# Cross attention: scores in row groups, probabilities transposed in halves of 64 tokens

## What was changed

The scores of "xa" take 32 rows per matmul instead of 128 (rows 32f to 32f+32 hold the four heads of that matmul). Those of "a2" become four matmuls of 64 rows and two heads' keys (154 columns) instead of two of 128 rows and 308 columns, with the two row halves writing to different banks; the heads of "a2" thus stand in another order in PSUM, which the values' index `k` follows. Each transpose of 128 tokens becomes two of 64 tokens, on rows 0 to 63 and 64 to 127, each into a bank of its own. ScalarE's copy moves the same elements in another layout. All numbers of `PLAN` and `LEAN` are new (their 152 lines are left out but for a few), and with them the order of all work and the bank assignment.

```diff
 PLAN = {
-    "a1.d.dve": 0.95, "a1.e.act": 0.57, "a1.g.0.pool": 1.35, "a1.g.1.pool": 2.03, "a1.g.2.pool": 1.09,
...
+    "a1.d.dve": 0.21, "a1.e.act": 0.19, "a1.g.0.pool": 0.83, "a1.g.1.pool": 1.24, "a1.g.2.pool": 0.93,
...
 LEAN = {
...
@@ -609,7 +609,7 @@
             return flat[b][:, at_col:at_col + 8 * CK].rearrange("p (h t) -> p h t", h=8)
 
         def xpT(b, h):
-            return wide_v[b][0:CK, 2 * h:2 * h + 2, :].rearrange("p k (h t) -> p (k h) t", t=P)
+            return wide_v[b][0:CK, 2 * h:2 * h + 2, :].rearrange("p k (h t) -> p k h t", t=64)
 
         def half(h):
             return slice(TH * h, TH * h + TH)
@@ -965,16 +965,27 @@
                     def scores(n):
                         i, hf = 2 * h + n // 2, n % 2
                         ps, full = room("XS", t, h, n)
-                        for k in range(2):
-                            f = 2 * hf + k
-                            m = mm(ps[:, k, 0:HG * CK], wide_q[b][:, 0 if t == "xa" else f, tok(i)], xk_wide[b][:, f].rearrange("p h t -> p (h t)"), start=True, stop=True)
+                        if t == "xa":
+                            for k in range(2):
+                                f = 2 * hf + k
+                                r = slice(DH * f, DH * f + DH)
+                                m = mm(ps[:, k, 0:HG * CK], wide_q[b][r, 0, tok(i)], xk_wide[b][r, f].rearrange("p h t -> p (h t)"), start=True, stop=True)
+                        else:
+
+                            for e in range(2):
+                                f = 2 * hf + e
+                                for k in range(2):
+                                    r = slice(2 * DH * k, 2 * DH * k + 2 * DH)
+                                    m = mm(ps[:, k, 2 * CK * e:2 * CK * e + 2 * CK], wide_q[b][r, f, tok(i)], xk_wide[b][r, f, 2 * k:2 * k + 2].rearrange("p h t -> p (h t)"), start=True, stop=True)
                         m.then_inc(*full)
 
                     def turns(n):
                         pe.wait_ge(*at("xprobs", t, h, n))
                         ps, full = room("XT", t, h, n)
-                        for k in range(8):
-                            m = pe.transpose(ps[0:CK, k // 4, (k % 4) * P:(k % 4 + 1) * P], xp(b, h, n)[:, k, :], ident[:, :])
+                        for e in range(8):
+                            for k in range(2):
+                                r = slice(64 * k, 64 * k + 64)
+                                m = pe.transpose(ps[0:CK, k, 64 * e:64 * e + 64], xp(b, h, n)[r, e, :], ident[r, r])
                         m.then_inc(*full)
 
                     def values(n):
@@ -988,11 +999,13 @@
                         if hf == 0:
                             x_out[:] = room("XO", t, h, n // 2)
                         ps, full = x_out
-                        for k in range(8):
-                            f, g = 2 * hf + k // 4, k % 4
+                        for q in range(2 * HG):
+                            e, g = divmod(q, HG)
+                            f = 2 * hf + e
                             hd = HG * f + g
+                            k = HG * e + g if t == "xa" else HG * (g // 2) + 2 * e + g % 2
                             m = mm(ps[DH * g:DH * g + DH, tok(f)], xv[t][b][:, DH * hd:DH * hd + DH],
-                                   xpT(b, h)[:, k, :], start=True, stop=True, tile_position=(0, DH * g))
+                                   xpT(b, h)[:, :, k, :], start=True, stop=True, tile_position=(0, DH * g))
                         if hf:
                             m.then_inc(*full)
                         else:
@@ -1397,7 +1410,7 @@
                                     act.wait_ge(*at("x_first_half", t, h, w - 1))
                                 else:
                                     act.wait_ge(*filled("XO", t, h, w // 2 - 1))
-                            A(xpT(b, h), ps[0:CK].rearrange("p n (h s) -> p (n h) s", h=4), ACT.Copy).then_inc(*free)
+                            A(xpT(b, h), ps[0:CK].rearrange("p n (h s) -> p n h s", s=64), ACT.Copy).then_inc(*free)
                             yield t, "e", h, w
                         if n < X_UNITS:
                             act.wait_ge(*emptied("XS", t, h, n))
```

More of the change, by code:

```diff
@@ L49 @@
 PLAN = {
[13 rows of a table removed]
[L63 to L82, removed]
@@ L83 @@
-    "xa.x.act": 0.88, "xa_norm.act": 0.17, "xa_norm.dve": 0.34, "xa_norm.pe": 0.08, "xa_out.dve": 0.64,
-    "xa_out.pe": 1.08, "xa_out.pool": 0.24, "xa_q.act": 0.48, "xa_q.pe": 0.79, "y_a1.pool": 0.9,
-    "y_a2.pool": 0.24, "y_b1.pool": 0.69, "y_b2.pool": 2.67, "y_xa.pool": 1.26,
[13 rows of a table added]
+    "ck_xa.pe": 0.5, "ck_xa.pool": 0.95, "ctx_norm.act": 1, "ctx_norm.dve": 0.34, "ctx_norm.pe": 0.26,
+    "ctx_stats.dve": 0.81, "ctx_stats.pool": 0.9, "ffn.dve": 2.5, "ffn.pe": 1.22, "ffn.pool": 0.71,
+    "ffn_hid.act": 0.83, "ffn_hid.pe": 1, "ffn_norm.act": 0.33, "ffn_norm.dve": 0.45, "ffn_norm.pe": 0.12,
@@ new lines @@
+    "gla.c.dve": 1.79, "gla.g.pe": 2.41, "gla.q.pool": 0.64, "gla.s.pe": 3.09, "gla.u.dve": 1.79,
+    "gla_exp.act": 2.25, "gla_in.act": 0.65, "gla_in.dve": 1.73, "gla_in.pe": 3.06, "gla_log.act": 1.15,
+    "gla_log.dve": 0.76, "gla_norm.act": 0.22, "gla_norm.dve": 0.23, "gla_norm.pe": 0.08, "gla_out.dve": 1.24,
+    "gla_out.pe": 0.75, "gla_out.pool": 1.09, "gla_ready.dve": 3.29, "gla_rms.act": 1.93, "gla_rms.dve": 1.63,
+    "gla_rms.pe": 0.91, "gla_soft.act": 1.27, "gla_sq.act": 0.55, "gla_sq.dve": 1.03, "gla_sq.pe": 0.65,
@@ new lines @@
+    "gla_sum.act": 0.94, "in_norm.act": 0.17, "in_norm.dve": 0.92, "in_norm.pe": 0.81, "in_stats.dve": 0.8,
+    "in_stats.pool": 0.47, "keys_a2.pool": 2.19, "keys_xa.pool": 2.65, "ln1_norm.dve": 2.68,
+    "ln1_norm.pool": 0.84, "ln1_pre.dve": 0.82, "ln2_norm.dve": 1.17, "ln2_norm.pool": 0.29,
+    "ln2_pre.dve": 0.93, "mix_kv.act": 0.7, "mix_kv.pe": 1.52, "mix_norm.act": 0.48, "mix_norm.dve": 0.6,
+    "mix_norm.pe": 0.53, "mix_scan.dve": 1.46, "mixed.dve": 1.5, "mixed.pe": 1.27, "mixed.pool": 0.71,
@@ new lines @@
+    "moe_gates.dve": 1.23, "moe_gates_fm.act": 0.24, "moe_gates_fm.pe": 0.3, "moe_hid.act": 1.1,
+    "moe_hid.pe": 1.62, "moe_mix.dve": 0.7, "moe_mix.pe": 0.43, "moe_norm.act": 0.14, "moe_norm.dve": 0.85,
+    "moe_norm.pe": 0.35, "moe_out.dve": 0.47, "moe_out.pe": 5.08, "moe_rnorm.pool": 0.38,
+    "moe_route.pe": 0.32, "moe_top.act": 0.05, "moe_top.dve": 1.17, "prep.act": 0.18, "prep.dve": 1.02,
+    "prep.pool": 1.07, "prep_c.dve": 0.23, "prep_w.act": 0.44, "prep_w.pe": 1.69, "shift.dve": 2.41,
@@ L86 @@
+    "shift.pe": 1.54, "shift.pool": 0.4, "ungated.pool": 0.61, "xa.e.act": 0.95, "xa.m.dve": 2.27,
+    "xa.o.act": 0.36, "xa.p.pool": 1.12, "xa.r.dve": 0.89, "xa.s.pe": 1.47, "xa.t.pe": 1.1, "xa.v.pe": 0.26,
+    "xa.x.act": 0.77, "xa_norm.act": 0.13, "xa_norm.dve": 0.43, "xa_norm.pe": 0.39, "xa_out.dve": 2.42,
+    "xa_out.pe": 1.87, "xa_out.pool": 1.13, "xa_q.act": 0.28, "xa_q.pe": 1.31, "y_a1.pool": 0.85,
+    "y_a2.pool": 0.29, "y_b1.pool": 1.24, "y_b2.pool": 1.65, "y_xa.pool": 1.16,
 }
 LEAN = {
[13 rows of a table removed]
@@ L102 @@
[L102 to L120, removed]
-    "xa.e.act": 0.36, "xa.m.dve": 0.15, "xa.o.act": 0.15, "xa.p.pool": -0.66, "xa.r.dve": -0.64,
-    "xa.s.pe": -0.78, "xa.t.pe": -0.84, "xa.v.pe": -0.58, "xa.x.act": -0.18, "xa_norm.act": 0.52,
@@ L123 @@
-    "xa_norm.dve": -1, "xa_norm.pe": 0.38, "xa_out.dve": 0.6, "xa_out.pe": 0.52, "xa_out.pool": -1,
-    "xa_q.act": -0.63, "xa_q.pe": -0.57, "y_a1.pool": 0.83, "y_a2.pool": -0.61, "y_b1.pool": 0.4,
-    "y_b2.pool": -0.23, "y_xa.pool": 0.8,
[13 rows of a table added]
+    "ck_a2.pe": -0.18, "ck_xa.act": 0.73, "ck_xa.pe": -0.27, "ck_xa.pool": 0.33, "ctx_norm.act": 0.11,
+    "ctx_norm.dve": -0.4, "ctx_norm.pe": 0.45, "ctx_stats.dve": 1, "ctx_stats.pool": 0.63, "ffn.dve": 0.75,
+    "ffn.pool": -1, "ffn_hid.act": 0.75, "ffn_hid.pe": -0.65, "ffn_norm.act": -0.14, "ffn_norm.dve": 0.09,
@@ new lines @@
+    "ffn_norm.pe": -0.54, "gla.c.dve": 0.66, "gla.g.pe": -0.42, "gla.q.pool": -0.91, "gla.s.pe": 0.36,
+    "gla.u.dve": 0.8, "gla_exp.act": -0.74, "gla_in.act": -0.2, "gla_in.dve": 0.6, "gla_in.pe": -0.96,
+    "gla_log.act": 0.37, "gla_log.dve": -0.2, "gla_norm.act": -0.23, "gla_norm.dve": 0.13,
+    "gla_norm.pe": -0.05, "gla_out.dve": 0.66, "gla_out.pe": -0.37, "gla_out.pool": -0.2,
+    "gla_ready.dve": -0.16, "gla_rms.act": -0.77, "gla_rms.dve": 1, "gla_rms.pe": 0.73, "gla_soft.act": -0.29,
@@ new lines @@
+    "gla_sq.act": -0.6, "gla_sq.dve": -0.2, "gla_sq.pe": -0.66, "gla_sum.act": 1, "in_norm.act": 1,
+    "in_norm.dve": -0.29, "in_norm.pe": 0.71, "in_stats.dve": -1, "in_stats.pool": -0.26,
+    "keys_a2.pool": -0.25, "keys_xa.pool": 0.93, "ln1_norm.dve": -0.65, "ln1_norm.pool": -0.61,
+    "ln1_pre.dve": -0.73, "ln2_norm.dve": -0.15, "ln2_norm.pool": 0.26, "ln2_pre.dve": -0.96,
+    "mix_kv.act": 0.72, "mix_kv.pe": 0.78, "mix_norm.act": 0.04, "mix_norm.dve": 0.29, "mix_norm.pe": 0.25,
```

(11 more changed lines are left out.)

## What the kernel has to compute

```python
# first layer ("a2"): D = 32; wq, wk, wv per head; without a mask
q = einsum('bsc,hcd->bhsd', xn, wq);  k = einsum('btc,hcd->bhtd', yn, wk);  v = ...
a = softmax(einsum('bhsd,bhtd->bhst', q, k) * D ** (-0.5), axis=-1)
o = einsum('bhst,bhtd->bhsd', a, v)
# second layer ("xa"): D_K = 8, with biases
scores = einsum('bhqd,bhkd->bhqk', qh, kh) / sqrt(8)
out = einsum('bhqk,bhkd->bhqd', softmax(scores, axis=-1), vh)
```

## Baseline

| | |
|---|---|
| time, median of 3 runs | 947.69 us (946.41 to 952.13) |
| the profiled execution, time | 944.86 us |
| its span | 943.1 us |
| mean granted TensorE clock | 0.962 |
| TensorE matmul busy | 825.2 us (87%) |
| VectorE busy | 717.5 us (76%) |
| ScalarE busy | 575.4 us (61%) |
| GpSimd busy | 439.3 us (47%) |

### Profiler output for the unedited kernel

How to read it: one execution, slowest core, us unless ns; L and a number is a source line. 1 busy time by engine, 2 the same in 40 slices (tenths; PEclk the granted TensorE clock), 3 DMA queues, 4 the chain that set the end, 5 groups by cost and what they waited for, 6 DMA issues and landing times.

```text
span 943.1 us, 17002 instructions
## 1 busy us (share of the span) xinstructions
PE 825.2 (87%) x6194; PEld 543.0 (58%) x6194; DVE 717.5 (76%) x1704; ACT 575.4 (61%) x1180; POOL 439.3 (47%) x453
## 2 busy tenths in 40 slices
PE   1699997999999978789987999898999998877998
PEld 0445564655877732467863445565677774335776
DVE  3877876987787589787778788678878757979763
ACT  0348866886657553456643879596855756444672
POOL 4346554764553225553333566456655420555420
PEclk9889998999999999899986999998999999999998
DMA  7610000000000000000000000000000000000000
GB/s 102 145 34 1 1 2 1 2 1 2 1 1 1 1 1 0 1 1 1 7 18 0 1 2 1 1 2 1 2 2 1 1 1 1 0 1 1 2 7 17
DMA packets 30733, 8.69 MB, mean 9 GB/s; under 512 B 20451, under 2 KB 30267, under 8 KB 30651
## 3 DMA queue, kind: packets, MB, share of 16 engines
q1 hardware_dynamic: 25904, 7.23, 3.7%
q10 hardware_dynamic: 4747, 0.37, 0.4%
HBM read 6.55 MB, written 1.05 MB: 8 GB/s over the span
## 4 chain that ended last, share of the span: by engine, by line
PE 50%; DVE 29%; ACT 9%; issue 7%; POOL 4%; SPq 1%; DMA 0%; DVEq 0%; POOLq 0%; ACTq 0%
PE psum L800 7%; PE psum L808 6%; PE psum L951 5%; PE psum L970 4%; DVE nmax L1524 4%; PE psum L939 4%; ACT room_p L1270 4%; DVE scratch L1704 3%; DVE sm L1699 3%; PE psum L977 3%; PE psum L821 3%; DVE wide_k L1621 2%; DVE stat L1651 2%; DVE sm L1708 2%; PE psum L785 2%
## 5 line engine op out<-in xcount | busy, mean ns | idle before, releaser
L1920 POOL TENSOR_TENSOR room_p<-room_p,rrec 128x1024 f32<-128x1024 f32 (+3 forms) x128 | 159.4, 1253 | 101.8 <-DVE rrec L1528 101.3
L1270 ACT ACTIVATE room_p<-psum,nmax 128x512 f32<-128x512 f32 x256 | 173.4, 705 | 14.5 <-DVE nmax L1524 14.3
L1524 DVE TENSOR_REDUCE nmax<-psum 128x2 f32<-128x1024 f32 x128 | 153.9, 1209 | 25.5 <-PE psum L800 25.5
L1961 POOL TENSOR_TENSOR rstd<-var_eps,minus_half 128x2 f32<-128x2 f32 x96 | 67.5, 703 | 179.4 <-DVE var_eps L1662 166.5
L1979 POOL TENSOR_TENSOR scratch<-scratch,sm 128x616 f32<-128x616 f32 x64 | 78.1, 1229 | 104.2 <-DVE sm L1710 104.2
L800 PE MATMUL psum<-wide_k,wide_q 32*128 32x512 f32 x512 | 106.8, 644 | 16.2 <-DVE scratch L1540 8.1
L808 PEld LDWEIGHTS psum<-ident,room_p 128*128 128x128 f32 x640 | 70.3, 143 | 47.1 <-issue 30.8
L808 PE MATMUL psum<-ident,room_p 128*128 128x128 f32 x640 | 86.4, 282 | 2.8 <-DVE room_p L1540 2.6
L970 PE MATMUL psum<-wide_k,wide_q 128*128 128x308 f32 x256 | 80.2, 445 | 4.6 <-ACT wide_q L1466 2.2
L1400 ACT ACTIVATE wide_v<-psum 77x1024 f32<-77x1024 f32 x64 | 64.0, 1012 | 28.8 <-PE psum L977 28.6
L977 PE MATMUL psum<-ident,scratch 128*77 128x128 f32 x512 | 68.1, 277 | 8.0 <-POOL scratch L1979 5.0
(11 more groups left out here) (259 smaller groups left out, 1686.9 us busy)
## 6 DMA issues: line engine op xcount, KB each, us to landing
x_in<-in_x_dram SPq DMA_DIRECT2D x8, 128.0 KB, 2.3
li_a<-in_L_xattn_a_li_w_dram SPq DMA_DIRECT2D x4, 256.0 KB, 4.4
out_dram<-x SPq DMA_DIRECT2D x8, 128.0 KB, 1.8
wq_a<-in_L_xattn_a_wq_dram SPq DMA_DIRECT2D x2, 256.0 KB, 3.6
wo_a<-in_L_xattn_a_li_w_dram SPq DMA_DIRECT2D x2, 256.0 KB, 4.0
wide_o<-in_L_ffn_w_dram SPq DMA_DIRECT2D x2, 256.0 KB, 4.1
moe_w<-in_L_ffn_w_dram SPq DMA_DIRECT2D x2, 256.0 KB
wk_a<-in_L_xattn_a_wk_dram SPq DMA_DIRECT2D x1, 256.0 KB, 4.9
```

Source lines behind the costliest of these rows:

```text
L1270: ins = A(p_ring[:, n % P_RING, g, :], ps[:, k, :], ACT.Exp, bias=nmax[b][:, n % 2, g:g + 1], accum_out=rsum[b][:, n % 2, g:g + 1])
L1524: V.tensor_reduce(nmax[b][:, n % 2, 2 * p:2 * p + 2], ps, AX_X, ALU.max, negate=True).then_inc(*by("row_max", n, p))
L1920: G.tensor_tensor(part_p, part_p, last(rrec[b][:, n % 2, 2 * p:2 * p + 2], T - (n % NT) * P), ALU.mult).then_inc(*by("p_scaled", n, p))
L1961: return G.tensor_tensor(dst, src, minus_half[0:src.shape[0], :].to_broadcast([src.shape[0], n]), ALU.pow).then_inc(*by(*tell))
```

## Forecast, written ahead of the run

TensorE was taken to bound the kernel, busy 825.2 of 943.1 us; scores (40 us) and transposes (19 us) take 59 us off it, 26 us come through, the order adds or loses some ten: 922 us, range 902 to 943.

## On the chip

The edit cost 5.1% of the run time.

The kernel became slower: 997.53 us (994.03 to 1004.84, 4 runs) against 947.05 us (946.28 to 952.13, 4 runs) before, ratio 1.051, 95% interval 1.0424 to 1.0597. The profiled execution of the changed kernel took 1004.84 us, its span is 1003.0 us, and TensorE's mean granted clock fell from 0.962 to 0.86.

A forecast was written before the change was run, and what follows sets the result against it.

The forecast's parts named there:

- what the narrow matmuls take off TensorE: Cross attentions, 64 units: scores 40 us and transposes 19 us less, TensorE falling by 59 us to about 766 us.
- the size put on the order: Order of the whole kernel's work: the new one may add or lose some ten microseconds.
- the clock, which was put at nothing: TensorE in the cross attentions: savings were taken from present durations, with no term for a change of clock.
- the share of the saving that comes through: Whole kernel: half of the chain's 38 us in scores and a quarter of its 28 us in transposes, 26 us.
- 0.63 was foretold: Cross-attention scores on TensorE: the new ones should take about half of 1.25 us a unit.
- 0.3 was said: Cross-attention transposes: halved ones save 0.3 us a unit, 19 us in all; 0.53 us if everything paired.
- 0.62 was said: Cross-attention scores: matmuls on different rows run two side by side, saving 0.62 us a unit, 40 us in all.
- The rival named: Transposes: 16 weight loads one after another, 1.79 us a unit, 47 us more, about 955 us; slower by over 1%: 0.07.

## Review

### Why the prediction was wrong

The prediction was 922 us, range 902 to 943, with 0.78 on faster; 997.5 us were measured. It summed what the narrow matmuls take off TensorE, let half of it through to the end, and gave the new order some ten microseconds either way. Three steps failed: the size put on the order, the clock, which was put at nothing, and the share of the saving that comes through.

**The order was mis-sized, and it is the main cause.** "The new order may add or lose some ten microseconds" was said of a table of numbers that nobody can read as a time, and no row stood behind the ten. The order alone (with the banks that go with it), with the old code, made the kernel 3.7% slower (984.75 us, ratio 1.0373, interval 1.0297 to 1.0450). By stretches of the trace, the difference of the spans to the kernel before (943.1 us) is as follows. The four batches run in two passes of two batches, here called lanes; in each pass the cuts are the first state matmul of the gated linear attention, the first values matmul of the second cross attention, and the first score matmul of the next pass:

| | pass 1, to gated linear attention | from there to cross attention 2 | from there to next pass | pass 2, to gated linear attention | from there to cross attention 2 | from there to the end | sum |
|---|---|---|---|---|---|---|---|
| changed kernel | +0.2 | +18.5 | +12.0 | -2.0 | +19.1 | +12.1 | +59.9 |
| old code, new order | -1.5 | +19.9 | +1.2 | +1.6 | +21.8 | -3.9 | +39.1 |
| new code, old order | +2.9 | +0.1 | +13.1 | -1.9 | +0.1 | +8.3 | +22.6 |

The order's loss shows in one place, twice: between the gated linear attention's first state matmul and the first values of the second cross attention. Most of it comes from the work ahead of it. In the old order the second lane comes to its input projection 20 us after the first, in the new one 41.5 us after it; TensorE has done 2237 records by the first state matmul at 330.7 us, where the old order had done 2291 by 332.2 us. The stretch then has to hold work of the second lane, its MLP and FFN above all, that the old order has behind it by then: 213 records and 66.0 us of busy TensorE in the first pass, in place of 136 and 49.2, while TensorE's idle time in it grew only from 15.6 to 18.8 us. What held the second lane up ahead of it is known in part: the self-attention's scores, the same matmuls at the same clock of 0.98, kept TensorE busy for 58.8 us in the first pass in place of 53.8, as fewer of them ran side by side. Over the whole kernel the new order makes TensorE busy for 30.5 us more with the same matmuls (855.7 against 825.2), of which 13.1 us are these scores. With the old tables put back from that point on, the first pass still took 77.6 us for the stretch and the second 65.0 us; with the new tables only from that point on, the first took 70.7 us and the second 83.0 us. Of the 3.7% each half-switched kernel has 1.5%. Why this order sets the lanes so far apart stays open. The guess that the first lane's last steps wait behind the second's scans did not hold: putting them ahead left the stretch at 86.4 and 83.8 us and made the kernel 1021 us long. The granted clock in the stretch also fell, from 0.97 to 0.90, and what of the 20 us is clock was not measured apart.

**The clock was left out of the sum.** The prediction took the durations of matmuls at the clock of the kernel before and assumed that half the work takes half the time. The new code alone, in the old order, is 1.5% slower (966.88 us, ratio 1.0154, interval 1.0090 to 1.0218), with a mean clock of 0.896 against 0.962. The cause is the scores of the second cross attention on 32 rows: with those alone on 128 rows again the new code in the old order is level with the kernel before (ratio 0.9982, interval 0.9934 to 1.0030), and in the new order, too, these scores on 128 rows gave 15 us back (982.4 in place of 997.5 us). What the traces show is this. At the end of the gated linear attention and the start of the second cross attention TensorE pauses again and again (6.2 us ahead of 383.1 us in the changed kernel, up to 2.0 us around 400 us), and the clock falls, in the kernel before and in the changed ones alike. In the kernel before it is at 0.66 over 397 to 402 us and at 1.00 over the next 5. In the changed kernel it stayed at 0.50 from 405 to 460 us, and over the last of this, 435 to 458.8 us, TensorE was hardly idle and did nothing but 32-row scores, 64-row transposes and 32-column values; it came back behind a 128-row projection. At the low clock a unit's 32-row scores take 1.40 us, more than the 1.30 of the 128-row ones at the full clock (1.25 by busy time), where 0.63 was foretold; at the full clock they take 0.79. The values take 1.08 us a unit at the low clock and 0.64 at the full one. With 128-row scores in only the first two of each four units, the clock stayed at 0.50 from 400 us until 128-row scores came again at 415.8 us, and the ratio was 1.0106. So what 32-row scores do here is to bring a fallen clock back later. That they make it fall is not shown, and neither is a rule by rows alone: in the mixture of experts behind this stage, where 128-row matmuls alternate with 8-row ones, the clock was at 0.50 to 0.53 with TensorE busy for 10.00 of 10 us, with the scores on 32 rows and on 128 rows alike. At the end of the kernel it is deeper in the new order (0.64 over the last 17 us with the old code, 0.81 in the kernel before), and its cause stays open.

The Trainium skill's page "TensorE: Matmul & The Clock Gate", in its part on the clock gate, says that the gate is set by how busy the array has been recently. By the profile's busy time alone this case differs: at 24.83 of 25 us busy the clock stayed at 0.50, and the measurement decides.

**The size of the savings was nearly right for the first cross attention.** At a clock of 0.95 to 1.00, in the first cross attention, 16 units' transposes take 12.21 us where they took 16.72, 0.28 us less a unit (0.3 was said). Its scores are busy 23.7/32 = 0.74 us a unit in place of 1.25, 0.51 less (0.62 was said). The 0.62 came from the self-attention's scores, read as two matmuls side by side; those rows give more, 512 records of 644 ns in 106.8 us, 3.1 at once, where the 128-row scores have 256 of 445 ns in 80.2 us, 1.4 at once. Work on different rows does overlap: four matmuls of 154 columns on 64 rows each take 0.74 us, where two of 308 columns on 128 rows, as many columns in all, took 1.25. The Trainium skill's page "TensorEngine Tiling (Array Packing)", under Key Properties, says that different tiles can load weights and multiply in parallel; the trace agrees, by these times.

**How much comes through was too high.** The sum let 26 of 59 us through, on the ground that TensorE was the busiest engine (87%) and had 7% of the chain that ended last in the scores and transposes. In the old order, with the clock trouble taken out, TensorE is only 9.6 us less busy (815.6 us), where 59 were said. In the two stretches with the first cross attention it is 7.2 and 7.4 us less busy, and these got 3.4 and 3.5 us shorter; elsewhere it is 5 us busier, and over the whole kernel nothing measurable is left. A likely reason, not tested, is that an order found for the old lengths leaves the other engines' waits where they were: GpSimd's longest wait for VectorE in the first of them sums to 27.5 us where it was 27.1.

**The rival named was not what happened.** It gave 955 us, for a kernel in which the doubled weight loads of the transposes run one after another at 0.112 us each. They are busy 53.7/1024 = 0.052 us each, and one lasts 188 ns: they overlap. The side it warned of was right, the mechanism was not, and the order and the clock, which made the loss, were not priced as rivals at all.

### What to carry to other kernels

When a change replaces wide matmuls by narrow ones that run side by side, read the granted clock of the stage in which they stand and of the stage before it: if the engine comes in at the low level, price the stage at both levels. Here putting one group of matmuls back on 128 rows was enough to undo the code's loss, and the narrow form did no harm where the clock came in high (the first cross attention, 0.95 to 1.00).

A new order of the whole kernel is a change of its own, with a price of its own, here 3.7%. Measure code and order apart, in a two by two, before either is credited; and compare how far the lanes have got at a few common events, which shows where an order wins or loses. Count the instructions between two events as well: a stretch also grows when work moves into it.

### What the runs showed of the hardware that was not expected

- TensorE can be busy for 24.83 of 25 us and stay at the 1.2 GHz level; with 128-row scores in the same stage it was busy for 21.41 of 25 us at 1.00. In the mixture of experts it was busy for 10.00 of 10 us at 0.50, with 128-row matmuls among the work.
- After a fall of the clock early in the second cross attention, the kernel with 128-row scores was back at 1.00 within 5 to 10 us, and the one with 32-row scores from there on needed about 20 us.
- Halving the transposes (16 of 64 columns in place of 8 of 128) took a unit from 1.05 to 0.76 us at a clock of 0.95 to 1.00, with twice the weight loads.
- The same 256 score matmuls of 32 rows kept TensorE busy for 106.8 us in one order and for 119.9 us in another, although one record lasts 644 and 650 ns: how many run side by side depends on the order.
- One kernel's time goes with its mean clock: the kernel before took 945.98 us at 0.959 and 959.39 us at 0.941 on the same chip.
